# Dot products of keys and queries: eight-term sums moved from a VectorE reduction to matmuls with the identity

## The diff under test

The products are written so that those of one inner index (0 to 7) of all distances lie side by side: 192 columns for keys, 320 for queries. TensorE adds the eight sets by matmuls with the identity, into banks of PSUM, and VectorE reads the sums from there when it scales them. In block 0 TensorE does this inside `stage(0)`, behind the heads' transposes; in later blocks inside `project`, the keys ahead of the wait for `mem_ready` and the queries behind the transposes of the reads. On VectorE the query products move ahead of the wait for `reads_std`, the scaling of the keys comes behind it, and the scaling of the queries behind `solve`. The factors `rk` are copied to SBUF.

```diff
@@ -44,6 +44,8 @@
 PARTS = tuple(range(0, NC + 1, PART))
 KEPT_CREDIT = 2
 READS = CK * (len(PARTS) - 1)
+K_DOTS = NC * sum(range(1, CK))
+Q_DOTS = K_DOTS + NC * CK
 SEG = 8
 NG = P // SEG
 
@@ -248,16 +250,19 @@
         qk_sq = region[:, 0:2 * HD * P].rearrange("p (s t i) -> p s t i", s=2, i=HD)
 
         during = Space(att.at)
-        pred = during.take(2 * PART * CK * HD * (HD + 1)).rearrange("p (c t j i) -> p c t j i", t=CK, j=HD, i=HD + 1)
+        during_space = during.take(2 * PART * CK * HD * (HD + 1))
+        pred = during_space.rearrange("p (c t j i) -> p c t j i", t=CK, j=HD, i=HD + 1)
         outer = during.take(HD * HD * (CK + 1)).rearrange("p (x s) -> p x s", s=CK + 1)
 
         post = Space(during.at)
         terms_space = post.take(4 * PART * HD * 3 * CK)
         terms = terms_space.rearrange("p (k c j x) -> p k c j x", k=4, j=HD, x=3 * CK)
 
-        score = terms_space[:, 0:10 * NC * HD]
-        kk_raw = terms_space[:, 10 * NC * HD:10 * NC * HD + 3 * P].rearrange("p (d t) -> p d t", d=3)
-        sq = score[:, 0:B * D].rearrange("p (b d) -> p b d", d=D)
+        q_dots = terms_space[:, 0:Q_DOTS * HD]
+        rk_kept = terms_space[:, Q_DOTS * HD:Q_DOTS * HD + 3 * P].rearrange("p (d t) -> p d t", d=3)
+        k_dots_first = during_space[:, 0:K_DOTS * HD]
+        k_dots_later = region[:, 3 * HD * P:3 * HD * P + K_DOTS * HD]
+        sq = terms_space[:, 0:B * D].rearrange("p (b d) -> p b d", d=D)
         reads = post.take(HD * P).rearrange("p (t j) -> p t j", j=HD)
 
         late = Space(att.at)
@@ -323,7 +328,8 @@
         rk, key_scale = coef_ps[:, 0:3, :], coef_ps[:, 3, :]
         kk = xt_eo_ps[:, 1, 0:3 * (P + 1) + 1]
         kb = gate_up_ps[:, 1:3, :].rearrange("p b (t i) -> p (b t) i", i=HD)
-        qk_raw = gate_up_ps[:, 3, 0:3 * P].rearrange("p (d t) -> p d t", d=3)
+        k_sums = gate_up_ps[:, 3, 0:K_DOTS]
+        q_sums = gate_up_ps[:, 0, HD * HD:HD * HD + Q_DOTS]
         fwd = gate_up_ps[:, 1:4, :].rearrange("p b x -> p (b x)")
         delta_ps = xt_eo_ps[:, :, 0:PART * CK * HD].rearrange("p b (c x) -> p b c x", x=CK * HD)
         turn = ctx.enter_context(nc.psum_tensor("turn", [P, 2, 4 * P], F32))
@@ -358,6 +364,7 @@
         att_free, ctrl_ready = sem("att_free"), sem("ctrl_ready")
         ang_reduced, sines_done, sincos_ready, qk_squared, q_ss_ready, k_std, pre_done = (
             sem(n) for n in ("ang_reduced", "sines_done", "sincos_ready", "qk_squared", "q_ss_ready", "k_std", "pre_done"))
+        k_dotted, k_added, q_dotted, q_added = (sem(n) for n in ("k_dotted", "k_added", "q_dotted", "q_added"))
         heads_in, k_squared, k_summed = sem("heads_in"), sem("k_squared"), sem("k_summed")
         halo_ready, pairs_used, vec_ready, vec_squared, chain_done = (
             sem(n) for n in ("halo_ready", "pairs_used", "vec_ready", "vec_squared", "chain_done"))
@@ -614,6 +621,9 @@
                     lane_group(u, [heads(r0 + r) for r in range(4)])
                     u += 1
 
+                if n == 0:
+                    add_key_dots(0)
+                    add_query_dots(0)
                 for half in range(2):
                     pe.wait_ge(turn_free, U + u + 1)
                     pe.matmul(bank(U + u), ones[0:1, :], over(lc[0:1, L_BOG:L_BOG + D], 1, 4), start=True, stop=False)
@@ -635,7 +645,23 @@
                 u += 1
                 assert u == STAGE_USES
 
-            def project(n, U):
+            def add_dots(n, out, dots, dotted, added):
+
+                pe.wait_ge(dotted, n + 1)
+                if n:
+                    pe.wait_ge(states_kept, (len(PARTS) - 1) * n + KEPT_CREDIT)
+                terms = dots.rearrange("p (i x) -> p i x", i=HD)
+                for i in range(HD):
+                    last = pe.matmul(out, ident, terms[:, i, :], start=(i == 0), stop=(i == HD - 1))
+                last.then_inc(added, 1)
+
+            def add_key_dots(n):
+                add_dots(n, k_sums, k_dots_later if n else k_dots_first, k_dotted, k_added)
+
+            def add_query_dots(n):
+                add_dots(n, q_sums, q_dots, q_dotted, q_added)
+
+            def project(n, U, more):
 
                 u = 0
 
@@ -679,6 +705,8 @@
                     last.then_inc(turned, 1)
                     u += 1
 
+                if more:
+                    add_key_dots(n + 1)
                 pe.wait_ge(mem_ready, 2 * (n + 1))
                 for half in range(2):
                     pe.wait_ge(turn_free, U + u + 1)
@@ -689,6 +717,8 @@
                     last.then_inc(turned, 1)
                     u += 1
 
+                if more:
+                    add_query_dots(n + 1)
                 for half in range(2):
                     pe.wait_ge(yv_ready, 2 * n + half + 1)
                     pe.wait_ge(turn_free, U + u + 1)
@@ -709,7 +739,7 @@
                 for n in range(NB):
                     if n + 1 < NB:
                         stage(n + 1, ring_of_stage(n + 1))
-                    project(n, ring_of_project(n))
+                    project(n, ring_of_project(n), n + 1 < NB)
 
             pe.wait_ge(c_in, 32)
             pe.wait_ge(consts_ready, 1)
@@ -922,6 +952,7 @@
                     u += 1
                 if first:
                     query_squares()
+                    place_values(0)
                 else:
                     recurrence_side(n - 1, B)
                 if n >= 2:
@@ -1057,7 +1088,6 @@
 
             def attention():
                 stage(0, RING_ATT, first=True)
-                place_values(0)
                 lane_norms(0, RING_ATT)
                 for n in range(NB):
                     more = n + 1 < NB
@@ -1377,40 +1407,51 @@
                     dve.tensor_tensor(ke_c[:, :, r], kb_c[:, :, r], over(now[CK - 2 - r][:, :, CK - 1], 2, HD), ALU.mult)
                 link(dve.tensor_copy(ke_c[:, :, CK - 1], kb_c[:, :, CK - 1]))
 
-            def dots(a, outs, d0):
-
-                a_c, kb_c, at, made = by_step(a), by_step(kb), 0, []
-                flat = "p c r i -> p c (r i)"
+            def dots(a, out, d0, done):
+
+                a_c, kb_c, at = by_step(a), by_step(kb), 0
+                by_entry = out.rearrange("p (i x) -> p i x", i=HD)
                 for d in range(d0, CK):
                     n_r = CK - d
-                    buf = score[:, at:at + NC * n_r * HD].rearrange("p (c r i) -> p c r i", c=NC, i=HD)
-                    at += NC * n_r * HD
-                    last = dve.tensor_tensor(buf.rearrange(flat), a_c[:, :, d:, :].rearrange(flat),
-                                             kb_c[:, :, 0:n_r, :].rearrange(flat), ALU.mult)
-                    made.append((buf, outs[d - d0][:, :, d:]))
+                    buf = by_entry[:, :, at:at + NC * n_r].rearrange("p i (c r) -> p c r i", c=NC)
+                    at += NC * n_r
+                    last = dve.tensor_tensor(buf, a_c[:, :, d:, :], kb_c[:, :, 0:n_r, :], ALU.mult)
+                last.then_inc(done, 1)
+
+            def summed(sums_ps, d0):
+
+                at, made = 0, []
+                for d in range(d0, CK):
+                    n_r = CK - d
+                    made.append(sums_ps[:, at:at + NC * n_r].rearrange("p (c r) -> p c r", c=NC))
+                    at += NC * n_r
+                return made
+
+            def key_products(n):
+
+                dots(k_t, k_dots_later if n else k_dots_first, 1, k_dotted)
+                link(dve.tensor_copy(rk_kept, rk))
+
+            def key_factors(n):
+
+                dve.wait_ge(k_added, n + 1)
+                for d, raw in enumerate(summed(k_sums, 1), 1):
+                    last = dve.tensor_tensor(by_step(kk[:, (d - 1) * P:d * P])[:, :, d:], raw,
+                                             by_step(rk_kept[:, d - 1, :])[:, :, d:], ALU.mult)
                 link(last)
-                for buf, out_d in made:
-                    last = dve.tensor_reduce(out_d, buf, AX.X, ALU.add)
-                link(last)
-
-            def key_products(n):
-
-                if n:
-                    dve.wait_ge(states_kept, kept(n - 1, 4))
-                raw = [by_step(kk_raw[:, d, :]) for d in range(3)]
-                dots(k_t, raw, 1)
+
+            def query_products(n):
+
+                dve.wait_ge(qk_squared, n + 1)
+                dots(q_t, q_dots, 0, q_dotted)
+
+            def query_factors(n):
+
+                dve.wait_ge(q_added, n + 1)
+                raw = summed(q_sums, 0)
+                dve.tensor_copy(by_step(qk[:, 0, :]), raw[0])
                 for d in range(1, CK):
-                    last = dve.tensor_tensor(by_step(kk[:, (d - 1) * P:d * P])[:, :, d:], raw[d - 1][:, :, d:],
-                                             by_step(rk[:, d - 1, :])[:, :, d:], ALU.mult)
-                link(last)
-
-            def query_products(n):
-
-                dve.wait_ge(qk_squared, n + 1)
-                raw = [by_step(qk[:, 0, :])] + [by_step(qk_raw[:, d, :]) for d in range(3)]
-                dots(q_t, raw, 0)
```

(9 more changed lines are left out.)

## The program it belongs to

```python
q = q * rsqrt(sum(q * q, -1) + 1e-12)          # k likewise; q, k: (batch, time, 16 heads, 8)
def step(carry, x):
    vec, St = carry
    ...
    pred  = einsum('bhij,bhi->bhj', St, kt)
    delta = vt - pred
    S_new = at * St + bt * (kt[..., :, None] * delta[..., None, :])
    read  = einsum('bhij,bhi->bhj', S_new, qt)
    return (vec_new, S_new), (vec_new, read)
```

## Where the time went without the edit

| | |
|---|---|
| time, median of 3 runs | 1222.78 us (1222.1 to 1225.92) |
| the profiled execution, own time / span | 1226.91 us / 1224.8 us |
| TensorE busy (matmul) | 839.9 us, 69% |
| VectorE busy | 850.0 us, 69% |
| ScalarE / GpSimd busy | 472.4 us / 694.1 us |
| mean granted TensorE clock | 0.797 of full speed |

### One profiled run, no edit

One profiled execution on the slowest core, in us unless ns is written; L12 is line 12 of the kernel. 1 busy time (PEld: TensorE's weight loads), 2 busy tenths in 40 slices (PEclk: granted clock), 3 DMA queues, 4 the chain that ended last, 5 costly groups with the idle time before them and its releaser, 6 DMA issues.

```text
span 1224.8 us, 19200 instructions
## 1 busy us (share of the span) xinstructions
PE 839.9 (69%) x5196; PEld 696.5 (57%) x5197; DVE 850.0 (69%) x1784; ACT 472.4 (39%) x874; POOL 694.1 (57%) x939
## 2 busy tenths in 40 slices
PE   6279999993969870697428972502057379999990
PEld 6179999993435460444424451302036279999990
DVE  5765555565649979996599839997925865556553
ACT  3654444442474542245412443101113654444440
POOL 2036777661059845989269852998420047777750
PEclk9989999996968865697756965655655589999996
DMA  8101111113000000000000000000005101111115
GB/s 343 69 22 45 47 47 47 45 43 116 33 35 17 1 1 0 7 11 1 1 0 1 1 0 1 1 0 0 0 1 206 69 28 47 47 47 47 47 37 212
DMA packets 16213, 52.80 MB, mean 43 GB/s; under 512 B 5464, under 2 KB 5856, under 8 KB 15392
## 3 DMA queue, kind: packets, MB, share of 16 engines
q1 hardware_dynamic: 7072, 33.57, 7.0%
q0 software_dynamic: 9088, 18.63, 5.0%
HBM read 35.53 MB, written 16.65 MB: 43 GB/s over the span
## 4 chain that ended last, share of the span: by engine, by line
PE 57%; DVE 21%; ACT 8%; POOL 7%; issue 5%; DMA 2%; SPq 0%; DVEq 0%; ACTq 0%; POOLq 0%; PEldq 0%
PE gate_up_ps L538 21%; PE xt_eo_ps L548 10%; PE turn L598 7%; DVE arena L1448 3%; PE turn L478 2%; PE turn L600 2%; PE turn L577 2%; DVE arena L1484 2%; DVE gate_up_ps L1490 2%; PE turn L496 2%; ACT arena L918 1%; POOL arena L1666 1%; PE turn L621 1%; PE xt_eo_ps L525 1%; PE turn L619 1%
## 5 line engine op out<-in xcount | busy, mean ns | idle before, releaser
L538 PE MATMUL gate_up_ps<-arena 128*128 128x128 f32 x2272 | 281.1, 278 | 0.0
L538 PEld LDWEIGHTS gate_up_ps<-arena 128*128 128x128 f32 x2272 | 269.2, 195 | 0.0
L1616 POOL DMA_INDIRECT arena<-xn_dram,token_of x142 | 140.9, 992 | 192.2 <-DVE token_of L1221 147.9
L1625 POOL DMA_INDIRECT y_dram<-arena,dest_of x142 | 143.3, 1009 | 87.2 <-issue 54.5
L548 PE MATMUL xt_eo_ps<-arena 128*128 x1136 | 150.3, 276 | 1.3 <-DVE arena L1256 1.3
L804 ACT ACTIVATE arena<-gate_up_ps 128x512 f32<-128x512 f32 x142 | 84.8, 597 | 168.5 <-PE gate_up_ps L538 168.5
L1733 POOL TENSOR_TENSOR arena<-states,arena 128x512 f32<-128x512 f32 x64 | 81.0, 1266 | 119.1 <-ACT arena L1055 59.8
L548 PEld LDWEIGHTS xt_eo_ps<-arena 128*128 128x128 f32 x1136 | 138.3, 192 | 1.7 <-issue 1.7
L1247 DVE TENSOR_TENSOR arena<-arena,gate_up_ps 128x512 f32<-128x512 f32 x142 | 97.6, 687 | 56.0 <-ACT arena L804 33.6
L1263 DVE COPY arena<-arena 128x512 f32 x142 | 61.1, 431 | 77.6 <-issue 76.6
L810 ACT ACTIVATE arena<-arena 128x512 f32 x142 | 89.6, 631 | 58.4 <-PE gate_up_ps L538 57.0
(11 more groups left out here) (253 smaller groups left out, 1626.6 us busy)
## 6 DMA issues: line engine op xcount, KB each, us to landing
arena<-y_dram SPq DMA_DIRECT2D x16, 512.0 KB, 4.9
xn_dram<-arena SPq DMA_DIRECT2D x10, 512.0 KB, 2.6
arena<-gate_wt SPq DMA_DIRECT2D x2, 2048.0 KB, 10.6
arena<-up_wt SPq DMA_DIRECT2D x2, 2048.0 KB, 15.0
arena<-down_wt SPq DMA_DIRECT2D x2, 2048.0 KB, 19.4
arena<-xn_dram,token_of POOLq DMA_INDIRECT x142, 2.6
y_dram<-arena,dest_of POOLq DMA_INDIRECT x142, 2.3
X<-hidden SPq DMA_DIRECT2D x4, 512.0 KB, 6.1
```

The source lines that it names most:

```text
L538: last = pe.matmul(ps[:, k % 2, c * P:(c + 1) * P], weights[:, k % 2, c * P:(c + 1) * P], xsT[:, k % 2, :], start=True, stop=True)
L1616: pool.indirect_dma_start(out=rows[:, k, :], out_offset=None, in_=xn_dram, in_offset=bass.IndirectOffsetOnAxis(ap=token_of[:, j:j + 1], ax ...
L1625: pool.indirect_dma_start(out=y_dram, out_offset=bass.IndirectOffsetOnAxis(ap=dest_of[:, j:j + 1], axis=0), in_=eo[:, j % STORES, :], in_o ...
```

## Measured

The kernel now needs 1.5% more time.

| | before | after |
|---|---|---|
| time, median (4 runs each) | 1222.99 us | 1241.47 us (1240.79 to 1244.03) |
| ratio, 95% interval | | 1.0151 (1.0128 to 1.0173) |
| span of the profiled execution | 1224.8 us | 1238.9 us |
| TensorE / VectorE busy | 839.9 / 850.0 us | 853.9 / 843.7 us |
| mean granted TensorE clock | 0.797 | 0.818 |

The kernel became 18.5 us slower. TensorE works 14.0 us more and VectorE 6.3 us less, which alone says nothing of the time.

A forecast was written before the change was run, and what follows sets the result against it. Waits were taken to run through TensorE's and ScalarE's next stage inside blocks and VectorE between blocks 0 to 1 and 1 to 2; 1222.8 + 20 + 11 - 2 gave about 1252 us, predicted as 1251, range 1237 to 1263.

The forecast's parts named there:

- Block 0: First block: TensorE waits for key products, adds keys and queries, so gate projections and squares end late; +20 us.
- The wait: Block 0: TensorE, free at about 363.5 us, waits until 373.4 for the key products.
- the query sums: Block 0: TensorE adds 8 x 320 query columns until about 388 us; priced at 6 to 10 us.
- The key sums: Block 0: TensorE adds 8 x 192 key columns from 373.4 until 379.4 us; priced at 3.5 to 6 us.
- the gate projections and squares behind the sums: Block 0: they follow the sums, faster at a risen clock, and end at about 395 instead of 375.35 us.
- Gaps between blocks: Blocks 0 to 1 and 1 to 2: later query products and sums ahead of last projections; twice 5.5 us, +11.
- The back payment of 2 us: Stages following the added sums: a warmer TensorE clock gives back 2 us.
- VectorE's scattered writes: VectorE's products written at a stride, about 1.8 ns each: keys 3.3 us for 1.88, queries 5.3 for 3.01.
- VectorE's net gain: VectorE drops reductions, about 5 us a block, but pays scattered writes and copies; gains only about 1 us.
- Third gap: Gap before the last block: costs nothing, because GpSimd's rotation sets that block.

## Afterwards

### Why the prediction held, and which of its terms were mis-sized

The kernel became slower by 18.5 us (1222.99 to 1241.47, ratio 1.0151), and 1251 us with 1237 to 1263 had been forecast. The direction and the place of the cost came as forecast; of its size, +28 us, two thirds came. The terms that missed nearly all missed to the same side, and only the width of the range held them.

**The main cause is the wait and the sums that stand ahead of other work in TensorE's program in block 0: 15.4 us.** TensorE is what the attention layer waits for there: the chain runs through its stage of the next block, while VectorE reaches group 22 of its recurrence early and idles there, 7.9 us before and 21.8 after. The change puts a wait for VectorE's key products, and then the sums, into TensorE's program order ahead of the gate projections. TensorE stood still for 9.43 us and added for 9.6 us; the gate projections that followed took 4.2 us instead of 7.9 (380.70 to 384.88, and 363.45 to 371.33 before), as the granted clock had risen from 0.50 to 1.00. 9.4 + 9.6 - 3.7 is 15.3, and block 1 starts 15.4 us later, counted from the key products. With block 0 alone put back to reductions, the kernel took 1227.07 us, 1.0023 of the kernel before; with the later blocks put back and block 0 left, 1.0111. With the same sums moved behind the gate projections and squares of the stage, the wait vanished, this stretch became 7.9 us shorter, and the ratio fell from 1.0151 to 1.0071; the sums themselves kept the other 7.4 us. The gaps between the blocks hold the rest: 0.2% by the medians, 2.8 us, with an interval of 0.1 to 5.5.

**Block 0, forecast +20 us, measured +15.4.** The mechanism was the one forecast: TensorE waits, adds, and block 1 starts late. The wait was 9.4 us for 9.9. The term that was too large is the query sums: 8.6 us for 2,560 columns, or 3.4 ns a column, had been forecast. They took 4.5 us (376.2 to 380.7), 1.8 ns a column: the granted clock, 0.52 while the keys were added, was 1.00 from there on. The key sums took 5.0 us for 6.0, and the gate projections and squares behind the sums 8.0 us for 7.

**Gaps between blocks, forecast +11 us for two, measured +2.2 (1.84 and 0.34).** This is the step that failed most. The order of events was right: the multiplication by the read norms comes 3.5 us later, and the last multiplication by the gates now waits for TensorE. But the prediction took the sums at 3.5 to 6 and 6 to 10 us and left the other matmuls of the gap at the pace they had before. Measured were 2.9 us for the keys and 4.5 to 5.1 for the queries, and the other matmuls became faster: in the second gap the clock stayed at 1.00 where it had been at 0.50 for 8 us (the first matmul with the row of ones took 2.07 us before, 1.12 after). There 3.5 us of later start and 4.5 us of query sums were met by 4.9 us given back by faster matmuls and shorter pauses and by 2.8 us that TensorE had been early, which leaves 0.3. The forecast's own terms do not give its 5.5 us a gap either: a start 4 us later and 6 to 10 us of sums, less those 2.8 us, are 7 to 11, so that a smaller figure was put down than its prices led to.

In the first gap the clock fell to 0.50 once more behind a pause, and the transposes there took 1.97 us where they took 1.09 in the second. In two kernels with the same code in this gap, block 0 put back and the sums of block 0 moved behind the squares, it grew by only 0.3 us. There the transposes took 1.1 us and the query sums 4.5, for 2.0 and 5.1, so 1.5 us of the 1.84 go with the clock, and 0.3 us a gap is what the new work costs without it. That the added sums themselves keep the clock up is likely from these rows and was not shown by a run of its own. The back payment of 2 us at the following stages was 1.4 (0.73 and 0.65).

**VectorE's scattered writes, forecast 3.3 and 5.3 us, measured 2.8 and 4.6.** The direction was right, and the pace a little too high: 2,560 products took 3.01 us before and 4.64 after. The reading behind it was wrong: 256 elements in 618 ns are 2.4 ns each, not the 1.8 written down, and at 2.4 the two terms would have been 3.7 and 6.2 us. That the pace came out at 1.8 ns is luck. VectorE's net gain was small, as forecast (6.3 us over four blocks), and in block 0 and the gaps none of it reached the end, as VectorE waited for TensorE there. With the products written side by side and every eighth column (32 bytes apart) read by TensorE, the products took 1.88 us again, the sums twice as long (5.82 for 2.87 us, 9.37 for 4.47), and the kernel stood at 1.0267. The Trainium skill, page "SBUF — State Buffer", section "Door 1: The DMA port swizzle", says that each access that crosses to a new line of 16 bytes pays a penalty, and that four fp32 elements are as far as one can step for free. The traces agree: the products, written 768 or 1,280 bytes apart, took 1.5 times as long, and the sums over columns 32 bytes apart 2.0 times. So the layout of the change is the better of the two; it is not what makes the kernel slower.

**Third gap, forecast 0.** It grew by 2.01 us, and the stretch behind it shrank by 1.91, so 0.1 us is left. The reason was the one forecast: in the last block VectorE waits for GpSimd, which does its read terms behind the rotation, and that wait became shorter (7.2 us before, 5.0 after).

### What to carry to other kernels

When work moves to an engine that runs in program order, ask what stands behind it in that order: a matmul that must wait for another engine holds every later one, here 9.4 us on the path that ended last, and placing it behind independent work gave that back. Price added matmuls, and those behind them, at both levels of the clock: a busier TensorE can find the higher one, as from 0.50 to 1.00 here, and the old kernel's pace then overstates the cost. Of two engines sharing a transposed layout, let the one that does not end last take the scattered side.

### What the runs showed of the hardware that was not expected

- An fp32 matmul with 128 rows took 1.75 to 1.87 ns a column at granted clock 1.00 (4.47 us for 8 x 320 columns, 2.87 for 8 x 192) when the columns lay side by side. When every eighth was read it took 3.7 ns at 1.00 (9.37 us) and 3.8 ns at 0.71 (5.82 us).
- The squares of block 0 did not become faster with the clock: 4.02 us at 0.50 before, 3.97 us at 1.00 after. Their stationary operand, the one loaded as weights, is every eighth column of its tile. That this is the reason was not tried alone.
- The clock behind a pause of about 3 us was not the same each time. In one execution TensorE ran at 0.50 behind a pause of 2.89 us and at 1.00 behind one of 2.99 us, in two gaps with the same code.
- Equal work differs with the granted clock. From the reciprocal of the rotation norms of the last block to the addition that ends it, 58.19 us passed in the kernel before and 53.78 with block 0 put back, where the code of this stretch is the same. In the last 21 us of it the clock was 0.58 in the kernel before:

```profile
900.00:921.00 21.00, 18.53 (x66) 11.65 (x64) 3.78 (x6) 1.56 (x3) 0.00 (x0) 0.58 0.00 1
```

and 0.74 with block 0 put back:

```profile
895.00:916.00 21.00, 15.06 (x66) 10.40 (x66) 5.51 (x7) 2.62 (x4) 0.89 (x4) 0.74 0.00 0
```

VectorE's wait for the last projections was 12.6 us there in the first and 8.3 us in the second, which is the difference. The changed kernel had the lower level as well (58.43 us, 0.58), and the kernel with the sums behind the squares the higher one (54.13 us, 0.74). That is 4.4 us between single profiled executions, a quarter of what was to be explained, and a reason to compare medians and stretches rather than two spans. What decides the level in this stretch stays open.
